# First self-attention of a two-layer decoder: loads issued later, normalisation three batches ahead, output one batch later, value and row bias taken together

### Which function is being tuned?

```python
def _L0_attn_ref(x, Wq, bq, Wk, bk, Wv, bv, Wo, bo):
    q = jnp.einsum('bsd,ed->bse', x, Wq) + bq
    k = jnp.einsum('bsd,ed->bse', x, Wk) + bk
    v = jnp.einsum('bsd,ed->bse', x, Wv) + bv
    qk = jnp.einsum('bsd,btd->bst', q, k)
    theta = 0.5 + 0.2 * jax.nn.sigmoid(qk) + 0.15 * jnp.tanh(qk) + 0.1 * jax.nn.relu(qk)
    attn = jax.nn.softmax(theta, axis=-1)
    out = jnp.einsum('bst,btd->bsd', attn, v)
    return jnp.einsum('bsd,ed->bse', out, Wo) + bo
...
x = x + _L0_attn_ref(_layernorm(x, axis=-1), ...)
```

### What was edited?

The sync engine's last loads of the first block (weights of the cross-attention) move into the second block, and the clearing of the scratch rows in DRAM into the block of the 16 batches. The narrow product of the row bias goes: the folded value weights get two more columns, so that the product for v yields the row bias and its half too, and one addition per tile takes all of them; `v_ps` becomes two PSUM banks. VectorE normalises batch b+3 where it normalised b+2, and adds the output of batch b-1 where it added that of b. ScalarE takes q ahead of the exponentials. TensorE's order is otherwise the same. The core of the diff:

```diff
@@ -196,20 +196,12 @@
                 for n in range(early.CONTEXT):
                     sp.dma_start(early.context[:, n * part:(n + 1) * part, :],
                                  tokens[:, n * part:(n + 1) * part, :]).then_inc(early.s_context[n], 16)
-                sp.dma_start(early.w_nat[:], rows(x0["w_in"])).then_inc(early.s_cross, 16)
-                sp.dma_start(early.wo_nat[:], rows(x0["w_out"])).then_inc(early.s_cross, 16)
-                sp.dma_start(early.out_bias[:], broadcast_row(x0["b_out"])).then_inc(early.s_cross, 16)
-                if scratch:
-                    sp.wait_ge(s_zeros, 1)
-                    for n in range(CLEARS):
-                        dst = scratch.tokens[n * CLEAR_ROWS:(n + 1) * CLEAR_ROWS, :].rearrange("(p r) d -> p (r d)", p=P)
-                        sp.dma_start(dst, zeros[:]).then_inc(s_cleared, 16)
...
         mqk = sb("mqk", [P, KC, DIM])
-        wvoT = sb("wvoT", [P, KC, DIM])
-        ucol = sb("ucol", [P, KC])
...
         s_pe, s_sb, s_wide = sem("prep_in_psum"), sem("prep_in_sbuf"), sem("wide")
         with nc.Block() as block:
+
+            @block.sync
+            def _(sp):
+                sp.dma_start(early.w_nat[:], rows(x0["w_in"])).then_inc(early.s_cross, 16)
+                sp.dma_start(early.wo_nat[:], rows(x0["w_out"])).then_inc(early.s_cross, 16)
+                sp.dma_start(early.out_bias[:], broadcast_row(x0["b_out"])).then_inc(early.s_cross, 16)
 
             @block.tensor
...
             def _(pe):
@@ -389,22 +384,22 @@
                     dve.tensor_scalar(bv_wide[:, k, :], sh.ones[:], b_col[:, 2, k:k + 1], None, ALU.mult).then_inc(s_wide, 1)
                 for n, out in enumerate((woT, mqk, wvoT)):
                     dve.wait_ge(s_pe, n + 1)
-                    dve.tensor_copy(out[:].rearrange("p k d -> p (k d)"), wt[:]).then_inc(s_sb, 1)
+                    dve.tensor_copy(out[:, :, 0:DIM], wt[:].rearrange("p (k d) -> p k d", k=KC)).then_inc(s_sb, 1)
                     context_stats(n)
                 context_stats(3)
                 dve.wait_ge(s_pe, 4)
-                dve.tensor_copy(ucol[:], wt[:, 0:2]).then_inc(s_sb, 1)
+                dve.tensor_copy(wvoT[:, :, DIM], wt[:, 0:2]).then_inc(s_sb, 1)
+                dve.tensor_scalar(wvoT[:, :, DIM + 1], wt[:, 0:2], 0.5, None, ALU.mult).then_inc(s_sb, 1)
                 dve.tensor_copy(qbias[:], wt[:, 2:4]).then_inc(s_sb, 1)
-                dve.tensor_copy(cq[:], wt[:, 4:5]).then_inc(s_sb, 1)
-                dve.tensor_tensor(vbias[:], wt[:, 256:512], vbias[:], ALU.add).then_inc(s_sb, 1)
-                dve.wait_ge(s_sb, 7)
+                dve.tensor_copy(vbias[:, DIM:DIM + 1], wt[:, 4:5]).then_inc(s_sb, 1)
+                dve.tensor_scalar(vbias[:, DIM + 1:DIM + 2], wt[:, 4:5], 0.5, None, ALU.mult).then_inc(s_sb, 1)
+                dve.tensor_tensor(vbias[:, 0:DIM], wt[:, 256:512], vbias[:, 0:DIM], ALU.add).then_inc(s_sb, 1)
+                dve.wait_ge(s_sb, 9)
 
         xn = sb("xn", [P, 2, TPB, DIM])
         xT = sb("xT", [P, 2, KC, SEQ])
         qT = sb("qT", [P, 2, KC, SEQ])
-        v = sb("v", [P, 2, TPB, DIM])
-        srow = sb("srow", [P, 2, TPB])
-        shalf = sb("shalf", [P, 2, TPB])
+        v = sb("v", [P, 2, TPB, DIM + 2])
...
         th = sb("th", [P, 2, TPB, SEQ])
@@ -416,26 +411,26 @@
         parts = sb("parts", [P, TPB, 6])
         means = sb("means", [P, TPB, 2])
         q_ps = ps("q_ps", [P, KC, SEQ])
-        v_ps = ps("v_ps", [P, TPB, DIM])
+        v_ps = [ps(f"v_ps{t}", [P, 512]) for t in range(TPB)]
         s_ps = [ps(f"s_ps{n}", [P, TPB, SEQ]) for n in range(2)]
         pT_ps = ps("pT_ps", [P, TPB, SEQ])
...
         o_ps = ps("o_ps", [P, TPB, DIM])
-        c_ps = ps("c_ps", [P, 2, TPB])
         xT_ps = wt
         s_xn, s_xTp, s_xT = sem("xn_ready"), sem("xT_in_psum"), sem("xT_ready")
-        s_qp, s_q, s_vp, s_v, s_row = sem("q_in_psum"), sem("q_ready"), sem("v_in_psum"), sem("v_ready"), sem("row_bias_ready")
+        s_qp, s_q, s_vp, s_v = sem("q_in_psum"), sem("q_ready"), sem("v_in_psum"), sem("v_ready")
         s_sc, s_tanh, s_relu, s_top = sem("scores_in_psum"), sem("tanhs_ready"), sem("relu_ready"), sem("top_ready")
         s_prob, s_pTp, s_pT, s_op, s_x = (sem("probs_ready"), sem("pT_in_psum"), sem("pT_ready"), sem("out_in_psum"),
                                          sem("x_updated"))
...
 
         with nc.Block() as block:
-            if s_cleared:
-
-                @block.sync
-                def _(sp):
-                    sp.wait_ge(s_cleared, 16 * CLEARS)
+            @block.sync
+            def _(sp):
+                for n in range(CLEARS):
+                    dst = scratch.tokens[n * CLEAR_ROWS:(n + 1) * CLEAR_ROWS, :].rearrange("(p r) d -> p (r d)", p=P)
+                    sp.dma_start(dst, zeros[:]).then_inc(s_cleared, 16)
+                sp.wait_ge(s_cleared, 16 * CLEARS)
 
             @block.tensor
...
                         for k in range(KC):
-                            pe.matmul(v_ps[:, t, :], xT[:, p, k, t * P:(t + 1) * P], wvoT[:, k, :], start=k == 0,
-                                      stop=k == KC - 1)
-                    for t in range(TPB):
-                        for k in range(KC):
-                            last = pe.matmul(c_ps[:, p, t:t + 1], xT[:, p, k, t * P:(t + 1) * P], ucol[:, k:k + 1],
-                                             start=k == 0, stop=k == KC - 1)
+                            last = pe.matmul(v_ps[t][:, 0:DIM + 2], xT[:, p, k, t * P:(t + 1) * P], wvoT[:, k, :], start=k == 0,
+                                             stop=k == KC - 1)
                     last.then_inc(s_vp, 1)
 
...
                 def tanhs(b, p):
                     act.wait_ge(s_sc, b + 1)
-                    act.wait_ge(s_row, b + 1)
+                    act.wait_ge(s_v, b + 1)
                     for t in range(TPB):
-                        act.activation(t1[:, p, t, :], s_ps[p][:, t, :], ACT.Tanh, bias=shalf[:, p, t:t + 1], scale=0.5)
-                        last = act.activation(t2[:, p, t, :], s_ps[p][:, t, :], ACT.Tanh, bias=srow[:, p, t:t + 1])
+                        act.activation(t1[:, p, t, :], s_ps[p][:, t, :], ACT.Tanh, bias=v[:, p, t, DIM + 1:DIM + 2], scale=0.5)
+                        last = act.activation(t2[:, p, t, :], s_ps[p][:, t, :], ACT.Tanh, bias=v[:, p, t, DIM:DIM + 1])
                     last.then_inc(s_tanh, 1)
...
                 def turn(b, p, a, m, z):
+                    if m:
+                        take_q(b + 1, 1 - p)
                     if z:
                         exponentials(b, p)
-                    if m:
-                        take_q(b + 1, 1 - p)
                     if a:
                         take_x(b + 2, p)
...
                 def take_v(b, p):
+                    dve.wait_ge(s_vp, b + 1)
+                    for t in range(TPB):
+                        last = dve.tensor_tensor(v[:, p, t, :], v_ps[t][:, 0:DIM + 2], vbias[:], ALU.add)
+                    last.then_inc(s_v, 1)
+                    dve.wait_ge(s_v, b + 1)
+
+                def theta(b, p):
                     step = Steps(dve, s_front, b * FRONT)
-                    dve.wait_ge(s_vp, b + 1)
-                    step.then(dve.tensor_scalar(srow[:, p, :], c_ps[:, p, :], cq[:, 0:1], None, ALU.add))
-                    dve.tensor_scalar(shalf[:, p, :], srow[:, p, :], 0.5, None, ALU.mult).then_inc(s_row, 1)
-                    for t in range(TPB):
-                        last = dve.tensor_tensor(v[:, p, t, :], v_ps[:, t, :], vbias[:], ALU.add)
-                    last.then_inc(s_v, 1)
-
-                def theta(b, p):
-                    step = Steps(dve, s_front, b * FRONT + 1)
                     dve.wait_ge(s_tanh, b + 1)
                     for t in range(TPB):
-                        last = dve.tensor_scalar(th[:, p, t, :], s_ps[p][:, t, :], srow[:, p, t:t + 1], 0.0, ALU.add, ALU.max)
+                        last = dve.tensor_scalar(th[:, p, t, :], s_ps[p][:, t, :], v[:, p, t, DIM:DIM + 1], 0.0, ALU.add, ALU.max)
                     last.then_inc(s_relu, 1)
 
                     step.then(dve.scalar_tensor_tensor(t1[:, p], t2[:, p], 1.5, t1[:, p], ALU.mult, ALU.add))
                     step.then(dve.tensor_tensor(th[:, p], th[:, p], t1[:, p], ALU.add))
                     step.then(dve.tensor_reduce(top[:, p], th[:, p], AXIS.X, ALU.max))
                     dve.tensor_scalar(top[:, p], top[:, p], -0.1, None, ALU.mult).then_inc(s_top, 1)
-                    assert step.count == FRONT - 1
+                    assert step.count == FRONT
 
                 def output(b, p):
                     step = Steps(dve, s_back, b * BACK)
@@ -597,17 +586,31 @@
                     batch_stats(dve, step, sh, b, parts, means[:])
                     assert step.count == BACK
 
-                def turn(b, p, a, m, z):
-                    if a:
-                        normalise(b + 2, p)
-                    if m:
```

(67 more changed lines are left out.)

### Where does the old version spend its time?

How to read it: one execution, slowest core, us unless ns; L and a number is a source line. 1 busy time by engine, 2 the same in 40 slices (tenths; PEclk the granted TensorE clock), 3 DMA queues, 4 the chain that set the end, 5 groups by cost and what they waited for, 6 DMA issues and landing times. The chain is left out here.

```text
span 3365.8 us, 59183 instructions
## 1 busy us (share of the span) xinstructions
PE 2683.5 (80%) x19603; PEld 2246.8 (67%) x19604; DVE 2061.4 (61%) x4389; ACT 1418.2 (42%) x3351; POOL 738.7 (22%) x667
## 2 busy tenths in 40 slices
PE   3877779999862699999059999999996799863596
PEld 2766568888752699999047777777776666652363
DVE  4554378898733577776566666666666577736223
ACT  1330134333330577776345545545553366630121
POOL 0000045545305100000723333333331011100203
PEclk9998689999965799999579999999998799965795
DMA  8000000000038665663400000000003633241463
GB/s 290 0 0 2 0 1 1 0 0 0 1 100 340 256 218 218 218 219 143 142 13 1 1 0 0 0 0 0 0 1 119 192 88 88 84 154 57 147 181 113
DMA packets 179378, 285.22 MB, mean 85 GB/s; under 512 B 22656, under 2 KB 154448, under 8 KB 165712
## 3 DMA queue, kind: packets, MB, share of 16 engines
q1 hardware_dynamic: 151296, 228.24, 20.5%
q10 hardware_dynamic: 18768, 30.55, 2.4%
q0 software_dynamic: 9216, 25.18, 2.3%
HBM read 198.14 MB, written 85.75 MB: 84 GB/s over the span
## 5 line engine op out<-in xcount | busy, mean ns | idle before, releaser
L1555 ACT ACTIVATE a_prob<-a_s_ps,a_ntop 128x256 f32<-128x256 f32 x512 | 235.6, 472 | 355.4 <-DVE a_ntop L1629 355.4
L1604 POOL TENSOR_TENSOR a_prob<-a_prob,a_rden 128x1024 f32<-128x1024 f32 x128 | 242.4, 1894 | 576.3 <-DVE a_rden L1634 576.3
L2170 ACT ACTIVATE x1a_prob<-x1a_st_ps,x1a_mask_now 128x512 f32<-128x512 f32 x256 | 162.3, 686 | 88.9 <-PE x1a_st_ps L2101 86.7
L2224 DVE TENSOR_REDUCE x1a_top<-x1a_s_ps 128x4 f32<-128x1024 f32 x128 | 155.9, 1222 | 70.8 <-PE x1a_s_ps L2085 69.1
L1629 DVE TENSOR_REDUCE a_ntop<-a_s_ps 128x4 f32<-128x1024 f32 x128 | 156.3, 1221 | 68.5 <-PE a_s_ps L1480 68.5
L1142 ACT ACTIVATE x0b_sq<-x0b_f 128x1024 f32<-128x1024 f32 x64 | 67.9, 1061 | 282.4 <-DVE x0b_f L1216 282.3
L68 PE MATMUL e0x_up_ps<-e0x_xT_high,e0x_up_w_high 128*128 128x256 f32 x624 | 180.7, 290 | 1.8 <-DVE e0x_up_w_low L2893 1.8
L2962 POOL DMA_INDIRECT e0c_ya<-sorted_results,e_slots x64 | 65.9, 1030 | 515.5 <-POOLq L2765 491.3
L68 PE MATMUL e0x_up_ps<-e0x_xT_high,e0x_up_w_low 128*128 128x256 f32 x624 | 177.8, 285 | 0.0
L68 PE MATMUL e0x_up_ps<-e0x_xT_low,e0x_up_w_high 128*128 128x256 f32 x624 | 177.6, 285 | 0.0
L68 PE MATMUL e0x_y_ps<-e0x_down_w_high,e0x_hT_high 128*128 128x256 f32 x624 | 176.7, 283 | 0.0
(11 more groups left out here) (568 smaller groups left out, 8711.9 us busy)
## 6 DMA issues: line engine op xcount, KB each, us to landing
e0x_up_raw<-up_rows SPq DMA_DIRECT2D x39, 1024.0 KB, 4.8
e0x_down_raw<-down_rows SPq DMA_DIRECT2D x39, 1024.0 KB, 5.4
x_qk<-head_rows SPq DMA_DIRECT2D x384, 64.0 KB
head_rows<-x1p_rows_out SPq DMA_DIRECT2D x32, 512.0 KB, 3.7
e1w_ew<-in_L_ffn_expert_w_dram SPq DMA_DIRECT2D x8, 2048.0 KB, 17.9
sorted_tokens<-zeros SPq DMA_DIRECT2D x12, 1024.0 KB, 21.1
e1x_xg<-sorted_tokens SPq DMA_DIRECT2D x96, 128.0 KB, 2.4
sorted_results<-e1x_y ACTq DMA_DIRECT2D x96, 128.0 KB, 2.4
```

Of the source, the lines that this page charges most:

```text
L1555: last = act.activation(prob[:, h % RING, n, t, :], s_ps[:, n, t * SEQ:(t + 1) * SEQ], ACT.Exp, bias=ntop[:, h % RING, n, t:t + 1], accum_ ...
L1604: last = pool.tensor_tensor(p, p, scale_of, ALU.mult)
L2170: last = act.activation(prob[:, c % 2, j, 2 * (h % 2):2 * (h % 2) + 2, :], st_ps[:, :, j * SEQ:(j + 1) * SEQ], ACT.Exp, bias=mask_now[:, p ...
L2224: dve.tensor_reduce(dst, s_ps[h % 2][:].rearrange("p n (t s) -> p n t s", t=TPB), AXIS.X, ALU.max).then_inc(s_max, 1)
```

### How fast was the old version?

| | before |
|---|---|
| median of 3 runs | 3350.76 us |
| the profiled execution | 3367.54 us |
| span of its core | 3365.8 us |
| TensorE busy over the span | 2683.5 us (80%) |
| VectorE, ScalarE, GpSimd busy | 2061.4, 1418.2, 738.7 us |
| first product of the scores, batch 0 | at 73.34 us |
| first product of the scores, batch 15 | at 250.73 us |
| 141.17 to 152.34 us: TensorE, VectorE, ScalarE busy | 8.57, 6.45, 4.17 us of 11.17 |
| granted TensorE clock, 96 to 130 us; 141.17 to 152.34 us; 219.5 to 253 us | 0.92; 0.98; 0.92 |

### What did the forecast say?

The prediction took the first block's sync-engine issues and the pipeline's loop through VectorE's output to set the time. Its sum was 3350.8 - 19.2 (loads) - 37 (14 turns) = 3295 us, between 3281 and 3313 us.

### Faster or slower?

The edit saved 2.3% of the run time.

The changed kernel takes 3273.9 us (median of four runs, 3270.4 to 3277.5) against 3349.6 us before (3347.9 to 3351.2): a ratio of 0.9774, 95% interval 0.9757 to 0.9791, or 75.7 us less. The forecast was 3295 us, between 3281 and 3313 us.

The account below looks back on a forecast made before the run.

Parts of the forecast that it names:

- The load block: First block: without the loads and clearing it should end with VectorE's statistics, a gain of about 19.2 us.
- The mechanism of the pipeline: 16-batch stage: taking the output one batch later removes VectorE's 3.95 us wait, leaving the loop through the scores, 8.6 us.
- The size of a turn: Pipeline of batches: 9.2 us a turn expected instead of 11.83 us, so 14 turns give 14 x 2.6 = 37 us.
- The allowance for dips of the clock: Pipeline turn: dips would now hit a TensorE with hardly any slack, so 9.2 us expected over the 8.6 us loop.
- The mean turn before: Pipeline before the change: (250.73 - 73.34) / 15 = 11.83 us a turn on average, dips of the clock included.
- by itself gives little: Pipeline on VectorE: normalising three batches ahead, taken alone, was expected to gain little; no size given.
- The end of the stage: After the last batch: no gain of its own was entered; later stages should only start earlier.
- The row bias: Pipeline on TensorE: dropping its product removes 0.95 us, leaving some 8 us of work a turn, just below the loop.
- The way to a slower kernel: Pipeline: busy TensorE's clock falls, turns take 14 us, kernel about 3363 us; chance of slower by over 0.2%: 0.02.

### Why was the prediction wrong?

The main cause of the measured outcome is the output of a batch taken one batch later. Before, VectorE waited 3.95 us in each turn for the output product of the same batch, and the next theta stood behind it, so that the loop was 11.07 us at full clock. In the kernel before, this move alone gave 53.2 us of the 75.7 us; undone alone in the changed kernel it cost some 60 us (3336.1 against 3273.9 us). It brought two gains at once: a shorter loop, and a TensorE that is busy enough for its clock to stay at the higher level. The moved loads, alone, gave 19.7 us. The two together are 72.9 us; the rest is too little for these times to settle.

**The load block: right.** The forecast was that the block would end with the statistics instead of with the sync engine's last issue, for 19.2 us. The next block started at 24.36 instead of 43.09 us, 18.7 us earlier, with VectorE waiting 0.55 instead of 19.69 us for the old one to end; with the loads moved alone the kernel took 3333.2 instead of 3352.9 us.

**The mechanism of the pipeline: right.** The forecast was that the loop through the output opens, and the one through the scores is left. In the changed kernel VectorE waits 0.17 us ahead of the output where it waited 3.95 us. With the output back in its own turn, VectorE waited 5 to 6 us a turn for the output product again. (The forecast gave 11.17 us for the turn that it read: from theta to theta it is 147.19 - 136.04 = 11.15 us, but from scores to scores 12.10 us. It entered no sum.)

**The size of a turn: the step that failed.** The forecast took "9.2 us a turn" and 14 x 2.6 = 37 us. The trace shows 8.33 us. The time between the first score products of batch 0 and of batch 15 fell by 177.39 - 126.48 = 50.9 us, 13.9 us more than forecast. It comes from three places.

- The allowance for dips of the clock, from 8.6 to 9.2 us, should not have been made: 14 x 0.6 = 8.4 us. It assumed that the dips would stay and hit a TensorE without slack. But they came from TensorE's idle time. Filling that idle time with useless transposes in the kernel before, which left its loop as it was, took the granted clock to 1.00 and the kernel from 3352.9 to 3341.2 us. The change filled it with the next batch's work. The changed kernel has one dip left in the 15 turns, in the second, behind 2.21 us in which TensorE was idle; that turn takes 9.66 us, which takes 1.3 us away from the gain.
- The loop was taken as 8.6 us from rows that still held a wait and a slower product: from the first exponential to the scores 1.87 us, now 147.61 - 145.97 = 1.64 us, and a score product of 1.99 us, now 1.89 us. The transposes of the tokens, held back by a late normalisation, had stood in that path. In all the loop is 0.27 us shorter than taken, 3.8 us in 14 turns. With the normalisation back to two batches ahead alone, a turn took about 0.35 us more and the 15 turns 3.8 us, so the forecast that it "by itself gives little" holds, but it is not nothing.
- The mean turn before was taken over all 15 as 11.83 us, though the first (8.72 us) is a start-up turn that hardly changed (8.50 us now). The other 14 took 12.05 us: 14 x 0.22 = 3.1 us.

Together 8.4 + 3.8 + 3.1 - 1.3 = 14.0 us, which is the difference but for rounding.

**The end of the stage: left out of the sum.** From the last batch's score product to the next stage it was 271.60 - 250.73 = 20.9 us and is 196.63 - 180.94 = 15.7 us: 5.2 us. In the kernel before these rows of the timeline stand there:

```profile
250.73 3.68 PE L476 MATMUL a_s_ps<-a_xT,a_qT 128*128 128x256 f32 x8
...
256.26 0.88 DVE L593 SCALAR_TENSOR_TENSOR x_resident<-a_o_ps,a_rden,x_resident 128x256 f32<-128x256 f32 x2 [6.10 <-PE a_o_ps L494]
...
258.32 0.87 DVE L578 TENSOR_SCALAR a_th<-a_s_ps,a_srow 128x256 f32<-128x256 f32 x2
```

The score product took 3.68 us, mostly at the lower level of the clock (granted clock 0.54; the tanhs start 3.71 us after it, against 182.87 - 180.94 = 1.93 us now): 1.8 us. The output of batch 14 with its statistics held the last theta back by 258.32 - 256.26 = 2.06 us; it now stands behind that theta, in VectorE's wait for the last output product. From the first of the last tanhs to that theta it was 3.88 us and is 1.60 us: 2.3 us. The remaining 1.1 us come from the last transposes and the last output product, which were slower before (1.12 and 3.72 us, now 0.66 and 3.44 us).

The sum: 18.7 for the loads, 50.9 for the turns and 5.2 for the end is 74.8 us, against 75.7 us measured and 56.2 us forecast.

**The row bias** came in only as 0.95 us less work for TensorE. With the narrow product put back alone a turn took 8.63 instead of 8.33 us, and the 15 turns 128.97 instead of 126.48 us, as the dip in the second turn was gone. The times (3282.4 against 3273.9 us) don't settle it to the microsecond, since their intervals overlap.

**The way to a slower kernel**, the clock falling because TensorE has hardly any slack, is what the runs turned round: in this stage the clock fell behind idle time of TensorE, and stayed up where TensorE was busy. Over 122.39 us in which TensorE was busy for 121.86 us (the output moved alone) it stayed at 1.00. TensorE's idle time in the kernel before, from 90 to 180 us (total us, times, longest):

```profile
PE a_wt L447 <- DVE a_xn L561: 18.4, 8, 2.6
```

The Trainium skill has the same in "TensorE: Matmul & The Clock Gate", section "A second HAM failure mode: psum-queue depth-cycling" (HAM is what gates the clock): a kernel whose TensorE is idle for short times between groups of matmuls, frequently enough, sees its clock go back and forth. This trace agrees: the kernel before had idle times of up to 2.6 us in its turns, ahead of the transposes of the tokens, and its clock fell seven times in 177 us. Not each of these idle times was followed by a fall.

### What carries over to other kernels?

In a software pipeline, find the engine that waits for the product of its own turn, and ask whether the next turn's work stands behind that wait; consuming the result one turn later opens the loop, and here it needed no new buffer. Before adding an allowance for clock dips, look at what TensorE does ahead of them: where they follow idle time, a change that removes the idle time removes the dips as well, and both gains belong in the sum. Leave start-up turns out of the mean that a steady turn is compared with. A block that ends when every engine has got through its list is lengthened by transfers that nobody waits for in it; move their issue to a block with time to spare.

### What did the runs show of the hardware?

- Useless work made the kernel faster: 14 extra transposes of the identity in each turn of the kernel before, 1.73 us of TensorE's time, gave 11.7 us by keeping the granted clock at 1.00.
- The issue of one and the same transfer of 1 MB took the sync engine 3.30 us where 4 MB of context had just been issued ahead of it, and 0.37 us in the later block. The twelve transfers of the clearing took 12.52 us to issue before and 13.45 us after; beside the first two turns of the changed kernel they moved 413 and 421 GB/s. With the loads and the clearing moved alone, the 15 turns took 178.79 against 177.39 us.
- With the output put back into its own turn in the changed kernel, TensorE had less work (8.02 against 8.89 us a turn at full clock) and a longer idle time (3.2 to 3.5 us a turn, against 2.2 to 2.6 us) than in the kernel before. Its clock fell more often, in 13 of 15 turns against 9, and the turns took up to 13.4 us at a clock of 0.87: taking work off an engine that waits in every turn gave nothing.
